# Experts' stage: eight implied waits per tile left out, and one register per tile for its expert

## The chip, the cores and the metric

The kernel runs on one core of a Trainium2 chip. The metric is the device time of one execution in microseconds (us), lower is better. The core has engines that run side by side, each with its own sequencer: TensorE (PE; its weight loads are listed apart as PEld), VectorE (DVE), ScalarE (ACT), GpSimd (POOL) and SyncE (SP, which here only issues DMAs). The engines meet only through semaphores: an instruction can wait until a semaphore has reached a number, and can raise one when it is done. An instruction carries one wait itself; each further wait stands ahead of it as an instruction of its own on that engine's sequencer.

## What is computed

One block of a vision model on `x` of 8 images, 128 channels, 32 x 32 positions, float32: attention within windows of 8 x 8, then a layer of 16 experts, of which each token uses two.

```python
x = x + conv(ln_c(x), wq, bq, wk, bk, wv, bv, wo, bo)   # attention in 8x8 windows
t = to_tokens(x)                                        # 8 x 1024 tokens of 128
t = t + ffn(ln_t(t), wg, w0, w1, wo)
# ffn: the two best of 16 gate logits, a softmax over the two as weights, and for each chosen expert e
#   h = silu(x @ w0[e]) * (x @ w1[e]);  out += weight * (h @ wo[e])     (256 hidden)
```

## The kernel before

The program has three parts, one after the other. The first, up to about 187 us, does the attention and, batch by batch, the choice of experts: each token's row is scattered by an indirect DMA into a table in HBM that is sorted by expert (`rows_first`). A short part in between turns the counts into tables: `row_at`, the first row of each tile of 128 rows, and `exp_at`, the expert that the tile belongs to.

The change lies in the experts' stage. It works through 158 tiles of 128 rows in two passes of 79 (`TL`), the first for each token's best expert, the second for its second best. For tile `t`:

- SP issues the gather of the tile's rows into slot `t % 12` of the ring `xg` (SBUF; called `late` in the profile). From tile 12 of a pass on it waits first until the scatter of the tile twelve back has landed (`y_out`).
- PE turns the rows (`turn_x`, L594) into PSUM; ACT rounds them to `x_hi` (`x_copy`, L758); DVE forms the rest `x_lo` (`x_rest`, L1031).
- PE computes the hidden layer (`hidden`, L601, L602, L604): three matmuls with 512 moving columns, x_hi with w_hi, x_hi with w_lo, x_lo with w_hi. ACT takes the silu of one half (`silu`, L763), DVE multiplies it with the other into `hid` (`product`, L1037).
- PE turns `hid` (`turn_h`, L609, L610), ACT copies it to `hT` (`ht_copy`, L769), and PE multiplies it with the second weight in two float32 matmuls (`down`, L617, L618; each runs as two passes).
- DVE weights the result (`y_gated`, L1046 or L1048), and POOL scatters it by an indirect DMA (L393 or L397), in the first pass into a second table sorted by the second expert, in the second pass into the table of sums.

The order on PE is written out by hand: in step `t` it issues `turn_x(t+1)`, `hidden(t)`, `down(t-2)`, `turn_h(t-1)`. Each buffer between the engines exists twice, so the tile two back must have left it; the second wait in most of these functions (`past(...)`, which leaves a wait with a number of 0 or less out; its instructions carry the line of that helper, L202) says so.

Which expert's weights a matmul reads is an address that PE holds in registers. `load_experts` (L585, in the profile TENSOR_LOAD) fills registers for four tiles by one instruction, in steps `t` with `t % 8` equal to 2 or 6, between `hidden(t)` and `down(t-2)`. Before the change a tile has two registers, one with expert x 512 for `hidden` and one with expert x 256 for `down`; `exp_at` holds both numbers. `expert(t, k)` copies one to a fresh register (`snap`, a MOVE of L589), from which the address operations (FUSED_REGOPS at L601, L617 and L618, ALU_OP at L602) make the addresses.

```python
for t in range(first, end + 2):
    if t + 1 < end:
        turn_x(t + 1)
    if t < end:
        hidden(t)
        if t % GR == 2 or t % GR == 6:
            load_experts(t + 2)
    if first <= t - 2:
        down(t - 2)
    if first <= t - 1 < end:
        turn_h(t - 1)
```

After the second pass a last part reads the table of sums back, turns it and adds it to `x` for the output.

Of the kernel before, what the change touches and what calls it, by code (L numbers as in the profile page):

```python
# [40 lines left out]
def emit(nc, x, wq, bq, wk, bk, wv, bv, wo, bo, wg, w0, w1, w2, out):  # L41
# [27 lines left out]
    with ExitStack() as ctx:  # L69
# [70 lines left out]
        done = sb("done", [E, 2, 2, TL])  # L140
        exp_at = sb("exp_at", [1, 2, TL, 2], I32)
        row_at = sb("row_at", [1, 2, TL], I32)
# [56 lines left out]
        def past(eng, s, v):  # L199

            if v > 0:
                eng.wait_ge(s, v)  # L202
# [200 lines left out]
        def _(pe):  # L403
# [174 lines left out]
            w2_v = w2_sb[:, :, :].rearrange("p e n -> p (e n)")  # L578
            exp_v = exp_at[:, :, :, :].rearrange("a k t n -> a (k t) n")
            expert_of = [pe.alloc_register(f"expert_of_tile{u}_{k}") for u in range(GR) for k in range(2)]  # L580

            def load_experts(t):
                n, u = min(GR // 2, TILES - t), t % GR
                if n > 0:
                    pe.load(expert_of[u * 2:(u + n) * 2],  # L585
                            exp_v[0:1, t:t + n, :].rearrange("p u k -> p (u k)"))

            def expert(t, k):
                return pe.snap(expert_of[t % GR * 2 + k], min_val=0, max_val=(E - 1) * 2 * M // (k + 1))  # L589

            def turn_x(t):
                pe.wait_ge(xg_in[t % XRING], (t // XRING + 1) * 16)
                past(pe, xlo_ok, t - 1)
                pe.transpose(bank[t % 2][:, 0:P], xg[:, t % XRING, XAT:XAT + P], ident[:, :]).then_inc(xgt_ps, 1)  # L594

            def hidden(t):
                at = expert(t, 0)
                pe.wait_ge(xhi_ok, t + 1)
                past(pe, hid_ok, t - 1)
                h, b, w = bank[2 + t % 2][:, :], t % 2, bass.ds(at, 2 * M)  # L600
                pe.matmul(h, x_hi[:, b, :], hi_v[:, w], start=True, stop=False)  # L601
                pe.matmul(h, x_hi[:, b, :], lo_v[:, w], start=False, stop=False)  # L602
                pe.wait_ge(xlo_ok, t + 1)
                pe.matmul(h, x_lo[:, b, :], hi_v[:, w], start=False, stop=True).then_inc(h_ps, 1)  # L604

            def turn_h(t):
                pe.wait_ge(hid_ok, t + 1)
                past(pe, ht_ok, t - 1)
                pe.transpose(bank[4 + t % 2][:, 0:P], hid[:, t % 2, 0:P], ident[:, :])  # L609
                pe.transpose(bank[4 + t % 2][:, P:M], hid[:, t % 2, P:M], ident[:, :]).then_inc(ht_ps, 1)  # L610

            def down(t):
                at = expert(t, 1)
                pe.wait_ge(ht_ok, t + 1)
                past(pe, ye_ok, t - 1)
                y = bank[6 + t % 2][:, 0:D]
                pe.matmul(y, hT[:, t % 2, 0:P], w2_v[:, bass.ds(at, D)], start=True, stop=False)  # L617
                pe.matmul(y, hT[:, t % 2, P:M], w2_v[:, D:][:, bass.ds(at, D)],  # L618
                          start=False, stop=True).then_inc(ye_ps, 1)

            pe.wait_ge(expert_ok, 2)
            pe.wait_ge(row_ok, 1)
# [27 lines left out]
        def _(act):  # L650
# [103 lines left out]

            def x_copy(t):
                act.wait_ge(xgt_ps, t + 1)
                past(act, h_ps, t - 1)
                act.copy(x_hi[:, t % 2, :], bank[t % 2][:, 0:P]).then_inc(xhi_ok, 1)  # L758

            def silu(t):  # L760
                act.wait_ge(h_ps, t + 1)
                past(act, hid_ok, t - 1)
                act.activation(sil[:, t % 2, :], bank[2 + t % 2][:, 0:M], ACT.Silu,  # L763
                               scale=xg[:, t % XRING, RS:RS + 1]).then_inc(sil_ok, 1)

            def ht_copy(t):
                act.wait_ge(ht_ps, t + 1)
                past(act, ye_ps, t - 1)
                act.copy(hT[:, t % 2, :], bank[4 + t % 2][:, 0:M]).then_inc(ht_ok, 1)  # L769
# [18 lines left out]
        def _(dve):  # L788
# [200 lines left out]
            def tables():  # L989
# [14 lines left out]
                for k in range(2):  # L1004
# [3 lines left out]
                    if k == 0:  # L1008
# [6 lines left out]
                                         op0=ALU.mult, op1=ALU.add).then_inc(row_ok, 1)  # L1015
                for n in range(2):
                    dve.tensor_scalar(exp_at[:, :, :, n],
                                      Q[0:1, 64 + 2 * TL:64 + 4 * TL].rearrange("p (k t) -> p k t", k=2),
                                      float(E - 1), float(2 * M // (n + 1)), ALU.min, ALU.mult).then_inc(expert_ok, 1)

# [6 lines left out]

            def x_rest(t):
                dve.wait_ge(xhi_ok, t + 1)
                past(dve, h_ps, t - 1)  # L1030
                dve.tensor_tensor(x_lo[:, t % 2, :], bank[t % 2][:, 0:P], x_hi[:, t % 2, :].bitcast(F32),  # L1031
                                  ALU.subtract).then_inc(xlo_ok, 1)

            def product(t):
                dve.wait_ge(sil_ok, t + 1)
                past(dve, ht_ps, t - 1)
                dve.scalar_tensor_tensor(out=hid[:, t % 2, :], in0=bank[2 + t % 2][:, M:2 * M],  # L1037
# [50 lines left out]
```

## Time and profile before

| | us |
|---|---|
| time, median of 3 runs | 494.96 |
| lowest and highest of them | 493.59, 501.19 |
| the profiled execution's own time | 494.17 |
| its span, first to last instruction | 492.4 |
| busy PE / PEld / DVE / ACT / POOL | 421.2 / 342.0 / 310.8 / 262.1 / 265.8 |

The profile is of one execution; its span is 1.8 us shorter than that execution's time. Busy times are of instructions that work on data; waits, moves, address operations and register loads of the sequencers are not in them, but can be asked for by source line, where they stand under the engine's name with a q (PEldq is PE's sequencer). [...]

### The profile page before, as it was taken

How to read it: one execution, taken by the hardware profiler on the slowest of the kernel's cores; microseconds unless marked ns; L12 is line 12 of the kernel's file. 1: busy time of each engine (PE TensorE's matmuls, PEld its weight loads, DVE VectorE, ACT ScalarE, POOL GpSimd, SP SyncE). 2: the span in 40 equal slices, each digit the busy share in tenths (PEclk: the TensorE clock that was granted, in tenths of full speed). 3: DMA queues.
4: the chain of work that ended last, by engine and by line, in shares of the span. 5: the costliest groups of instructions: out<-in, count | busy, mean ns of one | idle time of the engine just before them, and what ended most of it. 6: DMA issues, size and time to landing. Idle time of an engine off the chain costs nothing.

```text
span 492.4 us, 11313 instructions
## 1 busy us (share of the span) xinstructions
PE 421.2 (86%) x2860; PEld 342.0 (69%) x2860; DVE 310.8 (63%) x1097; ACT 262.1 (53%) x762; POOL 265.8 (54%) x318
## 2 busy tenths in 40 slices
PE   3798799999999511799999999948999999999475
PEld 2577788787878510588888888837888888888353
DVE  1378978898898821366666666634666666666253
ACT  3365477776766110366666666624666666666200
POOL 5059815557555775166666666641666666666400
PEclk9997799999999655799999999986999999999855
DMA  7999996001100115356665445325444444442399
GB/s 250 368 306 173 179 172 218 30 30 46 36 28 29 46 44 134 78 150 173 175 178 150 130 121 135 115 81 136 129 131 131 127 128 132 125 134 80 91 322 302
DMA packets 62275, 68.21 MB, mean 139 GB/s; under 512 B 7556, under 2 KB 52488, under 8 KB 61912
## 3 DMA queue, kind: packets, MB, share of 16 engines
q1 hardware_dynamic: 51248, 43.13, 36.6%
q0 software_dynamic: 8368, 20.03, 11.7%
q10 hardware_dynamic: 2600, 4.33, 2.5%
q8 instruction: 29, 0.48, 0.4%
q14 instruction: 30, 0.25, 0.2%
HBM read 37.03 MB, written 36.65 MB: 150 GB/s over the span
## 4 chain that ended last, share of the span: by engine, by line
PE 78%; DMA 6%; DVE 6%; issue 3%; SPq 2%; POOL 2%; ACT 2%; POOLq 0%; DVEq 0%; ACTq 0%
PE bank L617 9%; PE bank L601 8%; PE bank L604 8%; PE bank L602 8%; PE bank L618 7%; PE bank L498 5%; PE bank L511 4%; PE bank L594 4%; DMA late<-token_sums 4%; PE bank L609 3%; PE bank L610 3%; PE bank L456 3%; PE bank L449 3%; PE bank L443 3%; PE bank L520 2%
## 5 line engine op out<-in xcount | busy, mean ns | idle before, releaser
L1037 DVE SCALAR_TENSOR_TENSOR hid<-bank,late,sil 128x256 f32<-128x256 f32 x158 | 76.5, 484 | 74.8 <-ACT sil L763 74.8
L393 POOL DMA_INDIRECT rows_second<-late x79 | 76.6, 970 | 59.2 <-DVE late L1046 58.6
L397 POOL DMA_INDIRECT token_sums<-late x79 | 76.7, 971 | 57.0 <-DVE late L1048 54.6
L763 ACT ACTIVATE sil<-bank,late 128x256 f32<-128x256 f32 x158 | 75.1, 475 | 45.9 <-PE bank L604 45.9
L385 POOL DMA_INDIRECT rows_first<-rows,slot x64 | 65.0, 1016 | 43.0 <-ACT rows L663 25.2
L769 ACT COPY hT<-bank 128x256 f32<-128x256 f32 x158 | 59.1, 374 | 44.1 <-PE bank L610 43.6
L601 PE MATMUL bank<-w_hi,x_hi 128*128 x158 | 77.0, 488 | 0.0
L617 PEld LDWEIGHTS bank<-w_sb,hT 128*128 128x128 f32 x316 | 48.0, 189 | 41.3 <-issue 41.1
L617 PE MATMUL bank<-w_sb,hT 128*128 x316 | 65.1, 288 | 5.2 <-ACT hT L769 2.2
L1031 DVE TENSOR_TENSOR x_lo<-bank,x_hi 128x128 fp32r<-128x128 f32 x158 | 46.1, 292 | 33.0 <-ACT x_hi L758 32.9
L604 PE MATMUL bank<-w_hi,x_lo 128*128 x158 | 63.6, 402 | 0.0
L602 PE MATMUL bank<-w,x_hi 128*128 x158 | 63.1, 399 | 0.0
L594 PE MATMUL bank<-ident,late 128*128 128x128 f32 x158 | 44.3, 280 | 20.1 <-DMA late<-rows_first 13.5
L618 PE MATMUL bank<-w_sb,hT 128*128 x316 | 61.2, 275 | 0.0
L758 ACT CAST x_hi<-bank 128x128 fp32r<-128x128 f32 x158 | 42.9, 272 | 34.4 <-PE bank L594 34.4
L618 PEld LDWEIGHTS bank<-w_sb,hT 128*128 128x128 f32 x316 | 48.2, 193 | 0.0
L609 PE MATMUL bank<-ident,hid 128*128 128x128 f32 x158 | 43.3, 274 | 0.0
L610 PE MATMUL bank<-ident,hid 128*128 128x128 f32 x158 | 43.2, 274 | 0.0
L594 PEld LDWEIGHTS bank<-ident,late 128*128 128x128 f32 x158 | 22.7, 144 | 22.1 <-DMA late<-rows_first 14.9
L604 PEld LDWEIGHTS bank<-w_hi,x_lo 128*128 128x128 f32 x158 | 30.4, 192 | 7.1
L498 PEld LDWEIGHTS bank<-pT,vo_sb 64*128 64x128 f32 x256 | 26.8, 187 | 9.0 <-ACT pT L691 7.5
L601 PEld LDWEIGHTS bank<-w_hi,x_hi 128*128 128x128 f32 x158 | 30.6, 194 | 0.7 <-issue 0.4
(146 smaller groups left out, 779.5 us busy)
## 6 DMA issues: line engine op xcount, KB each, us to landing
late<-rows_second SPq DMA_DIRECT2D x79, 129.5 KB
late<-rows_first SPq DMA_DIRECT2D x79, 66.5 KB
w<-in_L_ffn_w SPq DMA_DIRECT2D x2, 2048.0 KB, 20.7
late<-token_sums SPq DMA_DIRECT2D x16, 256.0 KB, 4.5
out<-x_sb ACTq DMA_DIRECT2D x16, 256.0 KB, 4.5
rows_second<-nobody_second SPq DMA_DIRECT2D x16, 129.5 KB
nobody_first<-late SPq DMA_DIRECT2D x1, 2061.5 KB, 21.4
x_sb<-in_x SPq DMA_DIRECT2D x1, 2048.0 KB, 12.5
```

Source lines behind the costliest of these rows:

```text
L385: pool.indirect_dma_start(out=xs1_dram, out_offset=bass.IndirectOffsetOnAxis(ap=slot[:, b, j:j + 1], axis=0), in_=rows[:, b, j, :], in_off ...
L393: pool.indirect_dma_start(out=xs2_dram, out_offset=bass.IndirectOffsetOnAxis(ap=xg[:, u, 0:1].bitcast(I32), axis=0), in_=xg[:, u, XAT:XAT ...
L397: pool.indirect_dma_start(out=s_dram, out_offset=bass.IndirectOffsetOnAxis(ap=xg[:, u, TOK:TOK + 1].bitcast(I32), axis=0), in_=xg[:, u, YA ...
L594: pe.transpose(bank[t % 2][:, 0:P], xg[:, t % XRING, XAT:XAT + P], ident[:, :]).then_inc(xgt_ps, 1)
L601: pe.matmul(h, x_hi[:, b, :], hi_v[:, w], start=True, stop=False)
L602: pe.matmul(h, x_hi[:, b, :], lo_v[:, w], start=False, stop=False)
L604: pe.matmul(h, x_lo[:, b, :], hi_v[:, w], start=False, stop=True).then_inc(h_ps, 1)
L617: pe.matmul(y, hT[:, t % 2, 0:P], w2_v[:, bass.ds(at, D)], start=True, stop=False)
L618: pe.matmul(y, hT[:, t % 2, P:M], w2_v[:, D:][:, bass.ds(at, D)], start=False, stop=True).then_inc(ye_ps, 1)
L763: act.activation(sil[:, t % 2, :], bank[2 + t % 2][:, 0:M], ACT.Silu, scale=xg[:, t % XRING, RS:RS + 1]).then_inc(sil_ok, 1)
L769: act.copy(hT[:, t % 2, :], bank[4 + t % 2][:, 0:M]).then_inc(ht_ok, 1)
L1037: dve.scalar_tensor_tensor(out=hid[:, t % 2, :], in0=bank[2 + t % 2][:, M:2 * M], scalar=xg[:, t % XRING, RS:RS + 1], in1=sil[:, t % 2, :] ...
```

## The change

Three things change in the experts' stage, and nothing in the arithmetic on data or in the order of the instructions that do it.

- The second wait of `turn_x`, `hidden` and `turn_h` on PE, of `x_copy`, `silu` and `ht_copy` on ACT, and of `x_rest` and `product` on DVE is left out: eight per tile. Each is implied by waits that stand earlier on the same engine or on an engine that it waits for. The second wait of `down` (for `ye_ok`) stays. In the program PE has 340 separate waits for 808, ACT 121 for 589, DVE 12 for 324.
- `exp_at` holds one number per tile, expert x 256. A load fills four registers, one for each tile. `hidden` copies the register once, keeps the copy for `down` of the same tile, which comes two steps later, and gets its own address as this number times two in the weights' columns (`M // D`). PE has 158 MOVEs for 316.
- DVE writes the table of experts by one operation, not two, and PE waits for one.

```diff
--- before.py
+++ after.py
@@ -138,7 +138,7 @@
         nt_i = sb("nt_i", [E, 2, 2], I32)
         nt_f = sb("nt_f", [E, 3, 2])
         done = sb("done", [E, 2, 2, TL])
-        exp_at = sb("exp_at", [1, 2, TL, 2], I32)
+        exp_at = sb("exp_at", [1, 2, TL], I32)
         row_at = sb("row_at", [1, 2, TL], I32)
 
 
@@ -576,27 +576,25 @@
             hi_v = w_hi[:, :, :].rearrange("p e n -> p (e n)")
             lo_v = w_lo.rearrange("p e n -> p (e n)")
             w2_v = w2_sb[:, :, :].rearrange("p e n -> p (e n)")
-            exp_v = exp_at[:, :, :, :].rearrange("a k t n -> a (k t) n")
-            expert_of = [pe.alloc_register(f"expert_of_tile{u}_{k}") for u in range(GR) for k in range(2)]
+            exp_v = exp_at[:, :, :].rearrange("a k t -> a (k t)")
+            expert_of = [pe.alloc_register(f"expert_of_tile{u}") for u in range(GR)]
+            weights_at = {}
 
             def load_experts(t):
                 n, u = min(GR // 2, TILES - t), t % GR
                 if n > 0:
-                    pe.load(expert_of[u * 2:(u + n) * 2],
-                            exp_v[0:1, t:t + n, :].rearrange("p u k -> p (u k)"))
-            def expert(t, k):
-                return pe.snap(expert_of[t % GR * 2 + k], min_val=0, max_val=(E - 1) * 2 * M // (k + 1))
+                    pe.load(expert_of[u:u + n], exp_v[0:1, t:t + n])
 
             def turn_x(t):
                 pe.wait_ge(xg_in[t % XRING], (t // XRING + 1) * 16)
-                past(pe, xlo_ok, t - 1)
                 pe.transpose(bank[t % 2][:, 0:P], xg[:, t % XRING, XAT:XAT + P], ident[:, :]).then_inc(xgt_ps, 1)
 
             def hidden(t):
-                at = expert(t, 0)
+                weights_at[t] = pe.snap(expert_of[t % GR], min_val=0, max_val=(E - 1) * 2 * D)
+                at = weights_at[t] * (M // D)
                 pe.wait_ge(xhi_ok, t + 1)
-                past(pe, hid_ok, t - 1)
                 h, b, w = bank[2 + t % 2][:, :], t % 2, bass.ds(at, 2 * M)
                 pe.matmul(h, x_hi[:, b, :], hi_v[:, w], start=True, stop=False)
                 pe.matmul(h, x_hi[:, b, :], lo_v[:, w], start=False, stop=False)
@@ -604,13 +602,13 @@
                 pe.matmul(h, x_lo[:, b, :], hi_v[:, w], start=False, stop=True).then_inc(h_ps, 1)
 
             def turn_h(t):
                 pe.wait_ge(hid_ok, t + 1)
-                past(pe, ht_ok, t - 1)
                 pe.transpose(bank[4 + t % 2][:, 0:P], hid[:, t % 2, 0:P], ident[:, :])
                 pe.transpose(bank[4 + t % 2][:, P:M], hid[:, t % 2, P:M], ident[:, :]).then_inc(ht_ps, 1)
 
             def down(t):
-                at = expert(t, 1)
+                at = weights_at.pop(t)
                 pe.wait_ge(ht_ok, t + 1)
                 past(pe, ye_ok, t - 1)
                 y = bank[6 + t % 2][:, 0:D]
@@ -618,7 +616,7 @@
                 pe.matmul(y, hT[:, t % 2, P:M], w2_v[:, D:][:, bass.ds(at, D)],
                           start=False, stop=True).then_inc(ye_ps, 1)
 
-            pe.wait_ge(expert_ok, 2)
+            pe.wait_ge(expert_ok, 1)
             pe.wait_ge(row_ok, 1)
             pe.wait_ge(e2_in, 2 * 16)
             pe.wait_ge(e_lo, E)
@@ -753,19 +751,19 @@
             act.preload_act_table(ACT.Silu)
 
             def x_copy(t):
                 act.wait_ge(xgt_ps, t + 1)
-                past(act, h_ps, t - 1)
                 act.copy(x_hi[:, t % 2, :], bank[t % 2][:, 0:P]).then_inc(xhi_ok, 1)
 
             def silu(t):
                 act.wait_ge(h_ps, t + 1)
-                past(act, hid_ok, t - 1)
                 act.activation(sil[:, t % 2, :], bank[2 + t % 2][:, 0:M], ACT.Silu,
                                scale=xg[:, t % XRING, RS:RS + 1]).then_inc(sil_ok, 1)
 
             def ht_copy(t):
                 act.wait_ge(ht_ps, t + 1)
-                past(act, ye_ps, t - 1)
                 act.copy(hT[:, t % 2, :], bank[4 + t % 2][:, 0:M]).then_inc(ht_ok, 1)
 
             for first in (0, TL):
@@ -1013,10 +1011,9 @@
                                          in0=Q[0:1, 64:64 + 2 * TL].rearrange("p (k t) -> p k t", k=2),
                                          scalar=float(P), in1=iota_r[:, :].unsqueeze(1).to_broadcast([1, 2, TL]),
                                          op0=ALU.mult, op1=ALU.add).then_inc(row_ok, 1)
-                for n in range(2):
-                    dve.tensor_scalar(exp_at[:, :, :, n],
-                                      Q[0:1, 64 + 2 * TL:64 + 4 * TL].rearrange("p (k t) -> p k t", k=2),
-                                      float(E - 1), float(2 * M // (n + 1)), ALU.min, ALU.mult).then_inc(expert_ok, 1)
+                dve.tensor_scalar(exp_at[:, :, :],
+                                  Q[0:1, 64 + 2 * TL:64 + 4 * TL].rearrange("p (k t) -> p k t", k=2),
+                                  float(E - 1), float(2 * D), ALU.min, ALU.mult).then_inc(expert_ok, 1)
 
             dve.wait_ge(made_s, CONST0)
             for i in range(FIRST, PERIODS):
@@ -1026,14 +1023,14 @@
             tables()
 
             def x_rest(t):
                 dve.wait_ge(xhi_ok, t + 1)
-                past(dve, h_ps, t - 1)
                 dve.tensor_tensor(x_lo[:, t % 2, :], bank[t % 2][:, 0:P], x_hi[:, t % 2, :].bitcast(F32),
                                   ALU.subtract).then_inc(xlo_ok, 1)
 
             def product(t):
                 dve.wait_ge(sil_ok, t + 1)
-                past(dve, ht_ps, t - 1)
                 dve.scalar_tensor_tensor(out=hid[:, t % 2, :], in0=bank[2 + t % 2][:, M:2 * M],
                                          scalar=xg[:, t % XRING, RS:RS + 1], in1=sil[:, t % 2, :],
                                          op0=ALU.mult, op1=ALU.mult).then_inc(hid_ok, 1)
```

(Lines that only became blank or were blank are left out.)

On PE the row of instructions stays, and the waits in it change. Here is one step of the loop with a register load, before, from the third hidden matmul of one tile to that of the next; ISA is a fused address operation, and the waits that an instruction has, its own and the separate ones ahead of it, stand in brackets:

```order
L604 MATMUL bank<-w_hi,x_lo 128x512 [waits xlo_ok]
L585 TENSOR_LOAD exp_at
L617 ISA [waits ye_ok,ht_ok]
L617 MATMUL bank<-w_sb,hT 128x128
L618 ISA
L618 MATMUL bank<-w_sb,hT 128x128
L609 MATMUL bank<-ident,hid 128x128 [waits ht_ok,hid_ok]
L610 MATMUL bank<-ident,hid 128x128
L594 MATMUL bank<-ident,late 128x128 [waits xlo_ok,xg_in8]
L601 ISA [waits hid_ok,xhi_ok]
L601 MATMUL bank<-w_hi,x_hi 128x512
L602 REGISTER_ALU
```

The same step after the change (the lines are numbered two lower from here on, TENSOR_LOAD one higher):

```order
L602 MATMUL bank<-w_hi,x_lo 128x512 [waits xlo_ok]
L586 TENSOR_LOAD exp_at
L615 ISA [waits ye_ok,ht_ok]
L615 MATMUL bank<-w_sb,hT 128x128
L616 ISA
L616 MATMUL bank<-w_sb,hT 128x128
L607 MATMUL bank<-ident,hid 128x128 [waits hid_ok]
L608 MATMUL bank<-ident,hid 128x128
L591 MATMUL bank<-ident,late 128x128 [waits xg_in8]
L599 ISA [waits xhi_ok]
L599 MATMUL bank<-w_hi,x_hi 128x512
L600 REGISTER_ALU
```

Three waits are gone between one `down` and the next hidden layer. The rows do not show MOVEs; before, one stood ahead of the wait of L617 and one ahead of that of L601, after, only the latter.

On ACT one tile's three instructions before:

```order
L758 CAST x_hi<-bank 128x128 [waits h_ps,xgt_ps]
L763 ACTIVATE sil<-bank,late 128x256 [waits hid_ok,h_ps]
L769 COPY hT<-bank 128x256 [waits ye_ps,ht_ps]
L758 CAST x_hi<-bank 128x128 [waits h_ps,xgt_ps]
L763 ACTIVATE sil<-bank,late 128x256 [waits hid_ok,h_ps]
```

and after, where each keeps the wait for the matmul or transpose whose result it reads:

```order
L756 CAST x_hi<-bank 128x128 [waits xgt_ps]
L761 ACTIVATE sil<-bank,late 128x256 [waits h_ps]
L767 COPY hT<-bank 128x256 [waits ht_ps]
L756 CAST x_hi<-bank 128x128 [waits xgt_ps]
L761 ACTIVATE sil<-bank,late 128x256 [waits h_ps]
```

DVE changes in the same way at L1031 and L1037.

## Rows read from the trace of the kernel before

**Rows 1.** Page, busy us (share), instructions; chain that ended last, share by engine.
```profile
PE   421.2 (86%) x2860; PEld 342.0 (69%) x2860; DVE 310.8 (63%) x1097; ACT 262.1 (53%) x762; POOL 265.8 (54%) x318
...
PE 78%; DMA 6%; DVE 6%; issue 3%; SPq 2%; POOL 2%; ACT 2%; POOLq 0%; DVEq 0%; ACTq 0%
```
**Rows 2.** Windows: length, busy PE, PEld, DVE, ACT, POOL, clock, DMA share, GB/s.
```profile
200.00:322.00 122.00, 119.98 (x765) 98.04 (x766) 78.47 (x230) 78.37 (x232) 71.75 (x74) 0.99 0.51 142
...
334.00:461.00 127.00, 124.27 (x789) 102.04 (x789) 80.56 (x236) 80.22 (x236) 75.39 (x78) 0.98 0.43 122
```
**Rows 3.** Timeline of PE, 301.5 to 311: start us, us, engine, line, operation.
```profile
301.58 0.40 PE L604 MATMUL bank<-w_hi,x_lo 128*128 x1
...
302.82 0.39 PE L602 MATMUL bank<-w,x_hi 128*128 x1
303.05 0.40 PE L604 MATMUL bank<-w_hi,x_lo 128*128 x1
303.29 0.38 PE L617 MATMUL bank<-w_sb,hT 128*128 x2
...
304.52 0.39 PE L604 MATMUL bank<-w_hi,x_lo 128*128 x1
...
306.11 0.39 PE L602 MATMUL bank<-w,x_hi 128*128 x1
306.33 0.40 PE L604 MATMUL bank<-w_hi,x_lo 128*128 x1
...
310.76 0.40 PE L604 MATMUL bank<-w_hi,x_lo 128*128 x1
```
**Rows 4.** Timeline of PEld, 303 to 306.3; idle us before, and what ended it.
```profile
303.18 0.30 PEld L617 LDWEIGHTS bank<-w_sb,hT 128*128 128x128 f32 x2 [0.16 <-issue]
...
305.00 0.30 PEld L617 LDWEIGHTS bank<-w_sb,hT 128*128 128x128 f32 x2 [0.51 <-issue]
```
**Rows 5.** Line L604, each pass: count, ns min/median/max, first and last start us.
```profile
L604 PE MATMUL bank<-w_hi,x_lo x75: 388/397/400, 206.6 to 321.8; 128*128 x75
...
L604 PE MATMUL bank<-w_hi,x_lo x75: 388/397/400, 342.4 to 457.2; 128*128 x75
```
**Rows 6.** Line L585: steady part of each pass, load at 304.1, last load.
```profile
L585 PEldq TENSOR_LOAD <-exp_at x18: 587/590/764, 210.6 to 316.6; - x18
...
L585 PEldq TENSOR_LOAD <-exp_at x18: 332/590/593, 346.4 to 452.3; - x18
...
L585 PEldq TENSOR_LOAD <-exp_at x1: 592/592/592, 304.1 to 304.1; - x1
...
L585 PEldq TENSOR_LOAD <-exp_at x1: 332/332/332, 452.3 to 452.3; - x1
```
**Rows 7.** Timeline of PEld, 451.3 to 453.3: the weight load after the last load.
```profile
452.97 0.30 PEld L617 LDWEIGHTS bank<-w_sb,hT 128*128 128x128 f32 x2 [0.25 <-issue]
```
**Rows 8.** Lines L617, L618, L202 and L589: PE's sequencer, 303 to 305.
```profile
L617 PEldq FUSED_REGOPS  x1: 37/37/37, 303.1 to 303.1; - x1
...
L618 PEldq FUSED_REGOPS  x1: 51/51/51, 303.2 to 303.2; - x1
...
L202 PEldq EVENT_SEMAPHORE  x3: 51/51/51, 303.3 to 303.7; - x3
...
L589 PEldq MOVE  x1: 29/29/29, 304.7 to 304.7; - x1
...
L202 PEldq EVENT_SEMAPHORE  x1: 51/51/51, 304.8 to 304.8; - x1
...
L617 PEldq FUSED_REGOPS  x1: 37/37/37, 304.9 to 304.9; - x1
```
**Rows 9.** Page, costliest groups: busy us, mean ns, idle before, releaser.
```profile
L769 ACT COPY hT<-bank 128x256 f32<-128x256 f32 x158 | 59.1, 374 | 44.1 <-PE bank L610 43.6
```
**Rows 10.** Page, costliest groups; and SP's waits: us, times, longest.
```profile
L594 PE MATMUL bank<-ident,late 128*128 128x128 f32 x158 | 44.3, 280 | 20.1 <-DMA late<-rows_first 13.5
...
SPq L294 <- DMA token_sums<-late: 63.0, 53, 3.3
```

## The prediction

> **What bounds the kernel now.** I read the views in this order: busy time and the chain that ended last, the busy time by stretch, the experts' stage tile by tile on TensorE, and last the sequencer's own instructions, which the page does not count as busy. The chain that ended last lies on PE for 78%, and PE is the busiest engine [rows 1]. [...] So each pass ends when PE has issued its tiles, and what counts is how long one tile takes on PE.
>
> That time is not even. Take the start of the third hidden matmul (L604) as the mark of a tile. From 301.58 to 304.52 there are two tiles of 1.47 us, from 306.33 to 310.76 three of 1.48; the one between, 304.52 to 306.33, takes 1.81 [rows 3]. I call the first kind plain. In a plain tile the weight load of L617 starts 0.13 us after the start of L604 (303.05 to 303.18) and PE's weight loads idled 0.16 us before it. In the long tile it starts 0.48 after (304.52 to 305.00), having idled 0.51, and the profile names no semaphore for it but "issue" [rows 4]: it is the sequencer that was late, by 0.35 us.
>
> Why is in the sequencer's rows. At 304.1 PE's sequencer begins a TENSOR_LOAD of 592 ns, the load of eight registers that `load_experts` makes every fourth tile [rows 6]. Behind it stand a MOVE at 304.7, a wait at 304.8 and the address operations of L617 at 304.9, and the weight load follows at 305.00 [rows 8]. In the steady part there are 18 such loads in each pass, with medians of 590 ns [rows 6].
>
> How much that costs in all: from 206.6 to 321.8 us stand 75 tiles, from 342.4 to 457.2 another 75 [rows 5]. That is 115.2 and 114.8 us over 74 steps each. With a plain tile of 1.473 us (between the 1.47 and the 1.477 above) the steps would take 109.0 each, so the excess is 6.2 + 5.8 = **12.0 us** over 36 loads, 0.33 us for each, which agrees with the one tile read above. With 1.470 it is 12.4, with 1.477 11.4.
>
> **The change part by part.**
> *One register per tile.* A load now fills four registers, not eight. The trace has one such load: the last one, for two tiles of two registers each, took 332 ns instead of 590 [rows 6], so 0.26 us less. The MOVE behind the load (the second `snap`, L589 for `down`) goes too. Its own record is 29 ns, but MOVE, wait and address operations stand 0.1 us apart though their records are 29, 51 and 37 ns [rows 8]; so it is worth between 0.03 and 0.1 us. Together 0.29 to 0.36 us against a lateness of 0.35.
>
> [...]
>
> *The waits.* Three of PE's four separate waits per tile go (for `xlo_ok`, `hid_ok`, `ht_ok` of older tiles). All three stand in the sequencer between the address operations of L617 at 303.1 and the load at 304.1: three waits of 51 ns, 303.3 to 303.7 [rows 8]. Without them the load starts earlier by 3 x 0.05 to 3 x 0.1, 0.15 to 0.3 us. That the sequencer may run ahead follows from the order: what is left ahead of the load are a wait for `xhi_ok` and the ones on matmuls, of work done a tile earlier.
>
> Both together make the load's end 0.44 to 0.66 us earlier, against 0.35 late. So I expect no stall: at the price of each at its floor 0.09 us are left over. What is late next is then the wait of the weight load for `ht_ok`, the copy of hT on ACT (374 ns, which itself waits for PE's L610, 43.6 us in all [rows 9]), as in the plain tiles; it comes 0.13 us after L604, when the array is still busy with L604, so a long tile becomes a plain one.
>
> *In the plain tiles* the same waits and MOVEs go, and I cost that at nothing: the matmul of L617 starts 0.24 us after L604 (303.05 to 303.29), against 0.23 and 0.22 from L602 to L604 (302.82 to 303.05, 306.11 to 306.33) with the queue full [rows 3]. The array covers the sequencer there. If not, 0.01 us per tile is to be had, 1.6 us over 158.
>
> *The address arithmetic.* One fused operation on PE (L599 after) now multiplies the held number by two and gives three results, not two; L618 with three takes 51 ns, L617 with two 37 [rows 8]. 14 ns on 158 tiles are 2.2 us if they were on the path. They stand behind the removed waits, which give 51 ns or more each, so I take nothing.
>
> *ACT, DVE and the tables.* Three waits per tile on ACT and two on DVE go, and one DVE operation before the stage. ACT's hT copy already waits for PE L610 [rows 9], and both engines have a third of the time idle [rows 2], which hides them; cost nothing. The first load and the shorter table lie under the wait for the first gather (PE idle 13.5 us before L594 [rows 10]), nothing too. No DMA and no instruction that works on data is moved.
>
> *Sum.* The profiled execution took 494.17 us with a span of 492.4, and 494.17 - 12.0 = **482.2**. It is 0.8 us under the median of the runs shown, 494.96, which holds one run of 501.19; I predict from the profile's own time. One load at the start of the first pass lies outside the 36; it could add 0.3.
>
> **The rivals.**
> *A. The load still stalls a little.* In the one tile with a four-register load the weight load idled 0.25 us instead of 0.16 [rows 7], so it was 0.09 late, with the waits and the MOVE still there. If the sequencer does not gain its lead from the removed waits, because something else paces it ahead of the load, 36 x 0.09 = 3.2 us stay, or 36 x 0.06 = 2.2 with the MOVE taken out at its floor of 0.03: 484.4 to 485.4. Against it: the three waits do stand in the row of instructions ahead of the load.
>
> *B. The gather ring becomes the bound.* SP already waits for the scatter of the tile twelve back before it issues a gather, 53 times for 63.0 us in the second pass, and PE waited for a gather only at the two starts [rows 10]. So today PE sets the ring's pace and SP follows. Twelve tiles will pass in 17.7 us, not 12 x 1.555 = 18.7, one microsecond less. If the ring had less than that to spare, about half of the gain would come back: 488. Against: three plain tiles in a row run at 1.47 without a wait. The rows do not show the margin, so it keeps a chance.
>
> *C. The plain tiles get shorter too.* If the 0.01 us per tile above is the sequencer's, 482.2 - 1.6 = 480.6. [...]
>
> *D. Slower: the address multiplication costs.* Its place is the fused operation of L599, ahead of the first hidden matmul of each of 158 tiles. It decides only if a product costs the sequencer more than the waits it replaces plus the lead; from about 0.08 us per tile on the path (12.0 / 158) it eats the whole gain, at 0.1 the kernel takes 482.2 + 15.8 = 498.0. The row with three results, 51 ns [rows 8], speaks against it.
>
> **How the numbers follow.** My forecast has 0.70, with a range of its own of 481.2 to 484; A has 0.16, B 0.05, C 0.07, D 0.02. A measurement of this kernel tells about 2% from no change, and 2% under 494.96 is 485.06. Under it lie the forecast, C and some 0.09 of A: faster 0.70 + 0.07 + 0.09 = 0.86. Within 2% lie the rest of A and B: 0.12. D is counted as slower, 0.02. For 8 in 10 the range goes from C's end, 480.3, to A's, 485.5; with the median of before 0.8 above the profile's time it also holds my sum made against the median, 483.0. The predicted time is 482.2.
>
> **What would show it.** In the profile after, the loads of four registers should take about 332 ns, and the tiles that follow them should be 1.47 us apart like the others, 75 tiles in some 109 us. The idle time before the weight load of `down` should fall from 0.51 to 0.16 in the tiles with a load, or below where the sequencer leads. If it shows 0.25 there, A is right. If PE waits for gathers in the middle of a pass, B. If plain tiles fall under 1.465 us, C; if the first hidden matmul is late in every tile, D. The stages before 200 and after 461 us should keep their length; a gain or loss there would mean that my sum hit by luck.

## The result

The change makes the kernel faster by 2.6%: 482.74 us (median) against 495.65, ratio 0.9744 with a 95% interval of 0.9718 to 0.9771. The profiled execution took 483.00 us, its span 480.5 us, against 494.17 and 492.4 before. The forecast was 482.2, with a range of 480.3 to 485.5.

The page after, busy time by engine; the columns are those of [rows 1]:

```profile
PE   411.2 (86%) x2860; PEld 341.7 (71%) x2860; DVE 310.1 (65%) x1096; ACT 262.0 (55%) x762; POOL 265.9 (55%) x318
```

These counts add up to 7896 of the 9906 instructions in the profile after, and to 7897 of 11313 in the one before; the others are the sequencers' own: waits, moves, address operations, register loads and DMA issues. Of PE's separate waits at L202 the profile holds 275 after and 743 before, 468 fewer, as many as are gone from the program.

The work on data is the same in every engine's count but for the one table operation on DVE. PE's busy time falls by 10 us with the same 2860 matmuls, because a matmul's record goes on past the start of the next one, and so reached into the stall: before, the records of L602 and L604 are 0.39 to 0.40 us long where the next matmul starts 0.22 to 0.24 later, and the third hidden matmul of the long tile stands as busy from 304.52 to 304.91 [rows 3], with the next matmul at 305.01.

The third hidden matmul (now L602) in each pass, as in [rows 5]: count, ns min/median/max, first and last start.

```profile
L602 PE MATMUL bank<-w_hi,x_lo x74: 392/398/398, 206.7 to 314.1; 128*128 x74
...
L602 PE MATMUL bank<-w_hi,x_lo x76: 392/398/398, 334.6 to 444.9; 128*128 x76
```

In the first pass 107.4 us stand over 73 steps, in the second 110.3 over 75: 1.471 us per tile in both. Seventy-four such steps are 108.9 us, where they were 115.2 and 114.8 [rows 5], so the two passes lost 6.3 + 5.9 = 12.2 us. That is the whole change: 492.4 - 12.2 = 480.2, and the span is 480.5.

Tile by tile, the timelines of PE and PEld after, with a load of registers in this stretch (columns as in [rows 3] and [rows 4]):

```profile
296.43 0.40 PE L602 MATMUL bank<-w_hi,x_lo 128*128 x1
...
297.90 0.40 PE L602 MATMUL bank<-w_hi,x_lo 128*128 x1
...
299.14 0.39 PE L600 MATMUL bank<-w,x_hi 128*128 x1
299.37 0.40 PE L602 MATMUL bank<-w_hi,x_lo 128*128 x1
...
300.85 0.40 PE L602 MATMUL bank<-w_hi,x_lo 128*128 x1
```

```profile
298.03 0.30 PEld L615 LDWEIGHTS bank<-w_sb,hT 128*128 128x128 f32 x2 [0.17 <-issue]
299.50 0.30 PEld L615 LDWEIGHTS bank<-w_sb,hT 128*128 128x128 f32 x2 [0.17 <-issue]
300.97 0.30 PEld L615 LDWEIGHTS bank<-w_sb,hT 128*128 128x128 f32 x2 [0.17 <-issue]
```

All steps are 1.47 or 1.48, and the weight load of `down` idles 0.17 us in each of them, where a tile with a load had 0.51 [rows 4]. PE's sequencer around that load, by source line (as in [rows 8]), and the loads of the steady part of each pass (as in [rows 6]):

```profile
L586 PEldq TENSOR_LOAD <-exp_at x1: 375/375/375, 298.5 to 298.5; - x1
...
L202 PEldq EVENT_SEMAPHORE  x1: 51/51/51, 299.1 to 299.1; - x1
...
L615 PEldq FUSED_REGOPS  x1: 42/42/42, 299.4 to 299.4; - x1
...
L599 PEldq FUSED_REGOPS  x1: 46/46/46, 298.3 to 298.3; - x1
```

```profile
L586 PEldq TENSOR_LOAD <-exp_at x18: 331/397/611, 210.2 to 310.3; - x18
...
L586 PEldq TENSOR_LOAD <-exp_at x18: 327/331/538, 339.8 to 439.8; - x18
```

The load begins at 298.5, 0.9 us ahead of its tile's third hidden matmul (299.37); before it was 0.4 (304.1 to 304.52 [rows 3, 6]). It ends near 298.9, the wait for `ye_ok` is through at 299.1, and the address operations of L615 then stand until 299.4 for `ht_ok`. Before, they ran at 304.9, behind a load that was still busy when the third hidden matmul began. The sequencer is now early, and waits. What it waits for is ACT's copy of hT, which ends at 299.37:

```profile
299.00 0.37 ACT L767 COPY hT<-bank 128x256 f32<-128x256 f32 x1 [0.19 <-PE bank L608]
```

### The profile page after: what moved, and what is told of

Read it like the earlier page. It is cut to its first block, busy times and chain, and to the rows that moved or that the text cites. A ratio compares the mean times of both kernels' runs of the same rounds, so it can differ in the third digit from the quotient of the medians.

```text
span 480.5 us, 9906 instructions
## 1 busy us (share of the span) xinstructions
PE 411.2 (86%) x2860; PEld 341.7 (71%) x2860; DVE 310.1 (65%) x1096; ACT 262.0 (55%) x762; POOL 265.9 (55%) x318
## 4 chain that ended last, share of the span: by engine, by line
PE 77%; DMA 7%; DVE 6%; SPq 3%; POOL 2%; issue 2%; ACT 2%; POOLq 0%; DVEq 0%; ACTq 0%
PE bank L602 8%; PE bank L599 8%; PE bank L600 8%; PE bank L615 7%; PE bank L616 7%; PE bank L498 5%; DMA late<-token_sums 4%; PE bank L511 4%; PE bank L591 4%; PE bank L607 4%; PE bank L608 4%; PE bank L456 3%; PE bank L449 3%; PE bank L443 3%; PE bank L520 2%
## 5 line engine op out<-in xcount | busy, mean ns | idle before, releaser
L599 PE MATMUL bank<-w_hi,x_hi 128*128 x158 | 76.7, 486 | 0.0
L615 PEld LDWEIGHTS bank<-w_sb,hT 128*128 128x128 f32 x316 | 47.5, 189 | 29.5 <-issue 29.3
L602 PE MATMUL bank<-w_hi,x_lo 128*128 x158 | 63.7, 403 | 0.0
L615 PE MATMUL bank<-w_sb,hT 128*128 x316 | 61.6, 276 | 2.2 <-ACT hT L767 2.2
L600 PE MATMUL bank<-w,x_hi 128*128 x158 | 63.3, 400 | 0.0
L616 PE MATMUL bank<-w_sb,hT 128*128 x316 | 61.3, 276 | 0.0
L607 PE MATMUL bank<-ident,hid 128*128 128x128 f32 x158 | 43.3, 274 | 0.0
L602 PEld LDWEIGHTS bank<-w_hi,x_lo 128*128 128x128 f32 x158 | 30.4, 192 | 6.9
L600 PEld LDWEIGHTS bank<-w,x_hi 128*128 128x128 f32 x158 | 31.0, 196 | 0.0
## 6 DMA issues: line engine op xcount, KB each, us to landing
x_sb<-in_x SPq DMA_DIRECT2D x1, 2048.0 KB, 12.9
```

## The experiments

**The theory.** Call it the cover: PE's sequencer runs ahead of the array (the part of TensorE that multiplies) by some time, and a load of registers costs only what sticks out beyond that lead. Either half of the change should then do nearly the whole of it, and what a load costs should not go by its registers but by where it ends. The rivals: that the shorter load alone did it, that the waits alone did it, that each register or wait has a price that adds up, or that the waits on ACT and DVE had a part.

**1. The waits alone.** The kernel before, without the eight waits:

```diff
 def turn_x(t):
     pe.wait_ge(xg_in[t % XRING], (t // XRING + 1) * 16)
-    past(pe, xlo_ok, t - 1)
```
(and so in `hidden`, `turn_h`, `x_copy`, `silu`, `ht_copy`, `x_rest`, `product`; two registers per tile stay)

> The kernel before with its eight second waits per tile left out, and still two registers per tile (loads of eight registers, about 590 ns, two MOVEs per tile). Theory of the cover (the load costs only what sticks out beyond the sequencer's lead): three waits less ahead of the load let it begin about 0.4 us earlier; in the kernel after it begins 0.9 us ahead of the third hidden matmul (298.5 to 299.4), before 0.4 us (304.1 to 304.5). A load of 0.59 and three more instructions of 0.1 each then end at about that matmul, where the wait for hT falls anyway. So the waits alone give nearly all of the gain: 482 to 485 us beside about 495, ratio 0.973 to 0.98, and the tile with a load takes 1.47 to 1.52 us. Rival (the registers did it: the waits were hidden beside other work): about 495, ratio 1.00, the tile with a load stays at 1.80. Between them, if the prediction's prices of 0.05 to 0.1 us per wait are right: 0.05 to 0.2 us are left of 0.35 per load, 485 to 490.

Measured: 482.24 us, ratio 0.9713 (0.9677 to 0.975). The loads in the first pass, and the third hidden matmul in the middle of it:

```profile
L585 PEldq TENSOR_LOAD <-exp_at x18: 592/672/939, 210.7 to 311.7; - x18
...
L602 PE MATMUL bank<-w_hi,x_lo x64: 388/397/403, 216.0 to 309.6; 128*128 x64
```

The loads are as long as before or longer, and the tile is down to 93.6 / 63 = 1.486 us from 1.557 (115.2 / 74 [rows 5]). The waits alone give all that can be told apart from the whole change.

**2. The registers alone.** The kernel after, with the eight waits put back:

```diff
 def turn_x(t):
     pe.wait_ge(xg_in[t % XRING], (t // XRING + 1) * 16)
+    past(pe, xlo_ok, t - 1)
```
(and so in the other seven)

> The kernel after with all eight waits per tile put back: one register per tile, loads of four registers, one MOVE per tile. Theory of the cover: the load begins where it did before, 0.4 to 0.46 us ahead of the third hidden matmul, and takes 0.33 us with one MOVE less behind it; what sticks out is 0 to 0.1 us per load, so 483 to 486 us beside 495, ratio 0.975 to 0.982, the tile with a load 1.47 to 1.57. Rival (the waits did it): 491 to 495, ratio over 0.99. Second rival (the two parts add up, each with a share of the 12 us by its own saving, here 0.29 to 0.36 of the 0.44 to 0.66): 486 to 489.

Measured: 483.57 us, ratio 0.973 (0.9686 to 0.9774).

```profile
L586 PEldq TENSOR_LOAD <-exp_at x17: 327/330/402, 212.5 to 307.4; - x17
...
L604 PE MATMUL bank<-w_hi,x_lo x64: 395/397/401, 216.0 to 309.3; 128*128 x64
```

93.3 / 63 = 1.481 us per tile: the same again. So the two halves do not add up (two times 13 us would be 26), and neither is *the* cause: there were 0.33 us per load to remove, and each half alone removes nearly all of it (1.486 and 1.481 against 1.471 leave 0.06 and 0.04 us per load, four tiles).

**3. The waits on ACT and DVE alone.** The kernel before without the three waits on ACT and two on DVE, as in 1; PE as before.

> The kernel before with only the three waits per tile on ACT and the two on DVE left out; PE as before. Theory of the cover: nothing of this lies on the path, 494 to 496 us, ratio 0.997 to 1.003, and PE's idle time before L617's weight load stays at 0.51 in tiles with a load. Rival (the waits on ACT delay hT, for which PE's weight load waits): faster by up to 158 x 0.02 to 0.05 us, 487 to 492.

Measured: 496.57 us, ratio 1.0037 (1.0011 to 1.0062).

```profile
L604 PE MATMUL bank<-w_hi,x_lo x61: 388/397/402, 216.1 to 309.9; 128*128 x61
```

93.8 / 60 = 1.563 us per tile, the long tiles still there. These five waits gave nothing. The 0.4% upward is clear of its interval (executions of the kernel before, taken beside it, go from 493.47 to 497.21), and I give it no cause.

**4. A load issued twice: a miss.** Meant to make each load of the kernel before 0.59 us longer:

```diff
-                    pe.load(expert_of[u * 2:(u + n) * 2],
-                            exp_v[0:1, t:t + n, :].rearrange("p u k -> p (u k)"))
+                    for again in range(2):
+                        pe.load(expert_of[u * 2:(u + n) * 2],
+                                exp_v[0:1, t:t + n, :].rearrange("p u k -> p (u k)"))
```

> The kernel before with each load of registers issued twice, the same values into the same registers. Theory of the cover: before, the load already sticks out, so a second one of 0.59 us sticks out whole, 36 loads x 0.59 to 0.65 = 21 to 23 us more: 516 to 518, ratio 1.043 to 1.047. Rival (the long tile is not the load's own time but something that goes with it, as a fetch or a dependence once per load): much less, under 505.

Measured: 494.65 us, ratio 0.9992 (0.996 to 1.0024). The trace says why:

```profile
L586 PEldq TENSOR_LOAD <-exp_at x40: 336/590/783, 189.4 to 454.6; - x40
```

There are 40 loads, as many as before: of two loads that fill the same registers the first is never read, and the built program does not hold it. This is the kernel before once more, so it decides nothing between the theories; it shows only how closely the kernel repeats itself. Experiment 5 is the dose done so that it stays in.

**5. Longer loads in the kernel before.** One load of sixteen registers in place of eight, half of them read by nobody:

```diff
+            unused = [pe.alloc_register(f"unused{u}") for u in range(GR)]
 ...
-                    pe.load(expert_of[u * 2:(u + n) * 2],
-                            exp_v[0:1, t:t + n, :].rearrange("p u k -> p (u k)"))
+                    more = GR // 2 if n + GR // 2 <= TILES - t else 0
+                    pe.load(expert_of[u * 2:(u + n) * 2] + unused[0:more * 2],
+                            exp_v[0:1, t:t + n + more, :].rearrange("p u k -> p (u k)"))
```

> The kernel before, its loads filling sixteen registers, the eight of the next four tiles and eight that nothing reads. From 332 ns for four registers and 590 for eight a register costs 64.5 ns, sixteen 1.11 us. Theory of the cover: before, the load already sticks out, so each nanosecond more sticks out whole: 36 x 0.52 = 18.6 us more, about 514 beside 495.5. Rival (the long tile has a fixed cost per load that the registers do not set): under 500.

Measured: 513.58 us, 17.9 more than the 495.65 of the kernel before (expected 18.6); ratio 1.0326 (1.0204 to 1.0449).

```profile
L588 PEldq TENSOR_LOAD <-exp_at x16: 1102/1104/1283, 210.7 to 311.9; - x16
...
L607 PE MATMUL bank<-w_hi,x_lo x57: 388/397/399, 215.1 to 309.5; 128*128 x57
```

Sixteen registers take 1104 ns, as the line through 332 and 590 says. Where the load already sticks out, each nanosecond more is on the path: 17.9 us over 36 loads are 0.50 us of the 0.51 that a load became longer. There are only two executions, but the tiles say the same: 94.4 / 56 = 1.686 us against 1.557, times four 0.52.

**6 and 7. Longer loads in the kernel after.** Four registers that are read, and eight (experiment 6, the diff) or twelve (experiment 7) that are not:

```diff
+            unused = [pe.alloc_register(f"unused{u}") for u in range(8)]
 ...
-                    pe.load(expert_of[u:u + n], exp_v[0:1, t:t + n])
+                    more = 8 if n + 8 <= TILES - t else 0
+                    pe.load(expert_of[u:u + n] + unused[0:more], exp_v[0:1, t:t + n + more])
```

> The same with twelve registers, 0.85 us by the same price. Theory of the cover: ends about at the third hidden matmul and is 0.1 us late, 36 x 0.1 = 3.7 us more, 485 to 488. Rival (each register costs): 36 x 0.52 = 18.6 us more, 501. Second rival: 483.

> The kernel after, its loads filling sixteen registers, twelve of which nothing reads. Theory of the cover: the load begins 0.87 us ahead of the third hidden matmul and ends 0.24 behind it; with 0.25 us for the wait, the address operations and the start of the weight load it is 0.36 later than in a plain tile, 36 x 0.36 = 13 us more, about 496; tiles with a load take 1.8 us. Rival (each register costs its 64.5 ns wherever it stands): 36 x 0.77 = 28 us more, 511. Second rival (without the waits the sequencer is far enough ahead to hide any of these loads): 483.

Measured: 488.97 us with twelve registers, 498.03 with sixteen, against 482.74 with four: 6.2 and 15.3 us more. Loads and third hidden matmul, first with twelve, then with sixteen:

```profile
L588 PEldq TENSOR_LOAD <-exp_at x17: 849/907/1078, 210.6 to 308.4; - x17
...
L604 PE MATMUL bank<-w_hi,x_lo x62: 395/397/402, 216.0 to 309.2; 128*128 x62
```

```profile
L588 PEldq TENSOR_LOAD <-exp_at x17: 1102/1169/1286, 209.9 to 312.2; - x17
...
L604 PE MATMUL bank<-w_hi,x_lo x59: 396/397/402, 215.7 to 308.6; 128*128 x59
```

A price per register would have given 501 and 511, a sequencer far ahead 483 for both. The cover's 485 to 488 and 496 are each missed by about a microsecond or two, in one direction. In part that is because the loads of the first pass are longer than the price says (907 ns in the median where 850 were reckoned, 1169 where 1104 were). The last four registers cost 9.1 us, 0.25 us per load, which is their own 0.26: past the edge of the cover the whole length counted. Below it the loads of four registers, 397 ns in the median of the first pass and 331 in that of the second, cost nothing: 1.471 us per tile in both.

**The lead itself.** The cover can also be read from the sequencer's rows. In a plain tile the address operations of `down` stand for `ht_ok`, so they start later behind the wait for `ye_ok` than the 0.11 us that they need where nothing holds them (304.8 to 304.9 [rows 8]). A plain tile before, whose address operations run at 303.1 [rows 8], and one after:

```profile
L202 PEldq EVENT_SEMAPHORE  x1: 51/51/51, 302.8 to 302.8; - x1
...
L202 PEldq EVENT_SEMAPHORE  x1: 51/51/51, 297.0 to 297.0; - x1
...
L615 PEldq FUSED_REGOPS  x1: 42/42/42, 297.9 to 297.9; - x1
```

What is over the 0.11 is time that the sequencer has to spare. In the median of the plain tiles of the first pass it is 0.32 us before, 0.41 with the registers' half alone, 0.69 with the waits' half alone and 0.79 after. In the lead the savings do add up, then; in the time they do not. Before, a load with the step to the next instruction adds 0.66 us, 0.34 more than there is to spare, and that is the excess per load. In the kernel after, loads of twelve and sixteen registers add 0.97 and 1.23, so 0.18 and 0.44 should be late; the tiles, 93.2 / 61 = 1.528 and 92.9 / 58 = 1.602 us against 1.471, give 0.23 and 0.52 per load, a little more.

**8. More, shorter loads before.** Loads for two tiles in every second step, four registers each, with the waits and both MOVEs:

```diff
-                n, u = min(GR // 2, TILES - t), t % GR
+                n, u = min(2, TILES - t), t % GR
 ...
-                        if t % GR == 2 or t % GR == 6:
+                        if t % 2 == 0:
                             load_experts(t + 2)
```
(with one more load at the start)

> The kernel before, with all its waits and two registers per tile, but a load of four registers for two tiles in every second step instead of eight for four: the same registers in all, in 79 loads. Theory of the cover: each load of 332 ns sticks out by the 0.07 to 0.09 us that the last load of the kernel before showed, some 74 of them 5 to 7 us, so 6 of the 12 us come back: 488 to 491. Rival (the cost goes by the registers loaded): about 495 or, with a fixed cost per load, up to 500.

Measured: 488.25 us, ratio 0.9817 (0.969 to 0.9944).

```profile
L585 PEldq TENSOR_LOAD <-exp_at x36: 328/331/455, 206.8 to 312.9; - x36
...
L604 PE MATMUL bank<-w_hi,x_lo x63: 388/397/402, 214.9 to 308.8; 128*128 x63
```

93.9 / 62 = 1.515 us per tile. The same registers are loaded, in twice as many instructions, and more than half of the 12 us comes back, because each piece sticks out by only (1.515 - 1.471) x 2 = 0.09 us. The row of the last load of the kernel before [rows 7] had said 0.09.

**9. A matmul less.** What bounds the tile now? The kernel after without x_hi with w_lo:

```diff
                 pe.matmul(h, x_hi[:, b, :], hi_v[:, w], start=True, stop=False)
-                pe.matmul(h, x_hi[:, b, :], lo_v[:, w], start=False, stop=False)
                 pe.wait_ge(xlo_ok, t + 1)
```

> The kernel after without the second of the three hidden matmuls (x_hi with w_lo), which leaves the correction by the low part of the weights out: 0.23 us less of TensorE's work per tile. It asks what bounds the plain tile now. If the array does: the tiles take 1.24 us, 158 x 0.23 = 36 us less, about 447. If the loop through ACT's copy of hT does (transposes of one step, their copy on ACT, the weight load of the next step), which the trace after shows within 0.01 us of the array: the tiles stay at 1.46 to 1.48, 480 to 484. In between, ACT (1.12 us of work a tile) or POOL (0.97 us) bound at 1.25 to 1.4.

Measured: 482.37 us, ratio to the kernel before 0.9754 (0.9698 to 0.981): not faster at all than the kernel after. Its third hidden matmul, and a window with its length and the busy time of PE, PEld, DVE, ACT and POOL, the clock, the DMA share and GB/s:

```profile
L601 PE MATMUL bank<-w_hi,x_lo x65: 386/397/398, 215.7 to 309.8; 128*128 x65
...
215.00:310.00 95.00, 95.00 (x585) 69.34 (x583) 66.97 (x195) 65.41 (x195) 62.80 (x65) 1.00 0.56 159
```

The tile is 94.1 / 64 = 1.470 us, and the profile still counts PE as busy for the whole 95 us. A piece of its timeline:

```profile
302.02 0.27 PE L607 MATMUL bank<-ident,hid 128*128 128x128 f32 x1
...
302.33 0.37 ACT L766 COPY hT<-bank 128x256 f32<-128x256 f32 x1 [0.42 <-PE bank L607]
...
302.83 0.30 PEld L614 LDWEIGHTS bank<-w_sb,hT 128*128 128x128 f32 x2 [0.40 <-issue]
```

```profile
L614 PEldq FUSED_REGOPS  x1: 42/42/42, 302.7 to 302.7; - x1
```

A sixth of PE's time per tile is gone (0.23 of 1.471 us), and PE simply waits: its weight loads idle 0.40 us before `down` instead of 0.17. ACT's copy of hT starts when the turn (L607) is done, ends at 302.70, and the address operations that carry the wait for `ht_ok` run right then. The turn of one step, the copy on ACT, the weight load of the next step and PE's matmuls up to the next turn form a loop, and that loop alone takes 1.470 us. The view names "issue" there, since the wait stands in a sequencer's instruction; the copy's end beside it tells what it is.

**10. The same with the loop opened.** The second turn goes ahead of `down`:

```diff
-                    if first <= t - 2:
-                        down(t - 2)
                     if first <= t - 1 < end:
                         turn_h(t - 1)
+                    if first <= t - 2:
+                        down(t - 2)
```

> The kernel after without x_hi with w_lo (the correction by the low part of the weights is left out), and with turn_h(t-1) issued ahead of down(t-2) instead of behind it, so that ACT's copy of hT has down(t-2) as cover too. Theory of the loop (turn_h, copy on ACT, weight load of the next down set the tile at 1.47 us): the turn comes 0.44 us earlier, ACT's silu of the tile is then what the copy stands behind; third matmul to silu 0.44, silu 0.47, copy 0.37 and 0.13 to the weight load give 1.29 us per tile, 483 - 158 x 0.18 = 454, between 446 and 462. If the loop is not what bounds: still 480 to 484.

Measured: 455.81 us, ratio 0.919 (0.9148 to 0.9233). Third hidden matmul in the first pass, then PEld's waits in it (us in total, times, longest):

```profile
L601 PE MATMUL bank<-w_hi,x_lo x69: 387/397/402, 215.5 to 303.5; 128*128 x69
```

```profile
PEld bank L606 <- DVE hid L1033: 15.0, 63, 0.4
```

88.0 / 68 = 1.294 us per tile, where 1.29 was expected: the loop through hT was what held the tile in experiment 9. Who holds it now is not whom I had reckoned: the turn waits for `hid` from DVE, not `down` for the copy behind silu. The four terms of the expectation add up to 1.41 besides, not to 1.29, so that the number itself came true is luck; that the tile gets shorter once the loop is opened is not.

**11. All the work, loop opened.** The same edit on the kernel after, nothing left out.

> The kernel after with all its work and turn_h(t-1) ahead of down(t-2). It asks whether the array alone would be faster than the 1.471 us of a plain tile when the loop through hT is longer than it need be. Theory (loop and array end within 0.01 us of each other): 1.46 to 1.47 us, 481 to 483, not to be told from the kernel after. [...] A worse order (hid not ready in time for the turn): over 485.

Measured: 482.38 us, ratio 0.9743 (0.9672 to 0.9815), the same as the kernel after (482.74).

```profile
L602 PE MATMUL bank<-w_hi,x_lo x65: 390/394/401, 215.5 to 309.7; 128*128 x65
```

94.2 / 64 = 1.472 us per tile. PEld's waits tell that the loop is open: here its idle time before L615 in the whole run,

```profile
PEld bank L615 <- issue: 0.5, 2, 0.3
```

and in the kernel after that of the stretch from 215 to 310 alone:

```profile
PEld bank L615 <- issue: 11.0, 65, 0.2
```

So the array by itself takes 1.472 us too. The plain tile has two bounds that lie within 0.01 us of each other, and one has to move both to gain anything.

**12. A shorter ring.** `XRING = 8` in place of 12 in the kernel after.

> The kernel after with a ring of 8 gathered tiles, not 12. It asks how much the ring had to spare (rival B of the prediction). If the ring of twelve had over 5.9 us to spare (four tiles of 1.47 us), nothing changes: 482 to 484. If it was near its limit already (a spare of 1 us), each round of 8 tiles lacks 4.9 us, 0.6 us per tile over some 140 tiles: 560 to 575. By the landings of the profile (POOL's scatter 2.3 to 2.8 us, the gather 2.1) and three to four tiles of 1.47 us from the turn of a tile to its result, the loop takes 12 to 13 us, for which 8 tiles are 0 to 1.3 us too few: 483 to 505.

Measured: 509.8 us, ratio 1.0309 (1.0257 to 1.036).

```profile
L602 PE MATMUL bank<-w_hi,x_lo x57: 388/396/401, 215.5 to 309.0; 128*128 x57
```

PEld now waits for gathers in the middle of the pass, which it did not with twelve (its waits from 215 to 310):

```profile
PEld bank L591 <- DMA late<-rows_first: 7.6, 16, 1.2
```

93.5 / 56 = 1.670 us per tile, eight of which are 13.4 us: the time from a gather's issue to that of the next into the same slot. It is a little longer than the 12 to 13 that I had put together from landings, and so the time lies above the 483 to 505 expected. Twelve tiles of 1.471 us are 17.7, so the ring of twelve has 4.3 us to spare.

## Why the prediction was right

*What bounds, and the excess.* It holds. PE fills the passes after the change too: it is busy for 114.11 of 115 us from 200 to 315 and for 117.00 of 117 from 329 to 446, both at a granted clock of 0.98 of full speed. The excess of 12.0 us over 36 loads was there to be had, and 12.2 went from the two passes (the medians are 12.9 apart, 11.4 to 14.0 by the interval). The other stages kept their length to within half a microsecond, so the sum did not hit by luck.

*The registers' price.* It holds: 332 ns for four and 590 for eight, and 849 at the least for twelve and 1104 in the median for sixteen (experiments 5 and 6). Removing 0.29 to 0.36 us was put at just about the lateness, and experiment 2 shows that it is. One sign did not come: the loads of the first pass after the change took 397 ns in the median, not 332. Those 0.07 us lay inside the lead and cost nothing.

*The waits' price* was too low. I took 0.05 to 0.1 us each; the sequencer's spare time grows by 0.37 us with three waits less (0.32 to 0.69), some 0.12 each. By my price the waits alone would have left 0.05 to 0.2 us of the 0.35; experiment 1 left 0.06. The record of a wait tells less than half of that: 51 ns stand for 0.12 us of the sequencer. The forecast did not hang on it, since with the shorter load already the low price was enough.

*That both together overdo it* was in the sum (0.44 to 0.66 against 0.35); experiments 1 and 2 show it from both sides.

*What is late next.* The wait for `ht_ok`, as written. But "the array covers" was only half of it: experiment 9 shows that this wait alone holds the tile at 1.471 us, and experiment 11 that the array does so as well. The sum did not feel the difference, as the two are equal. Had a plan gone on from PE's 119.98 busy us of 122 [rows 2] to taking work off PE, it would have gained nothing.

*Rival A* (0.09 us left per load) is out: the weight load idles 0.17 in tiles with and without a load. *Rival B*, the ring, has 4.3 us to spare, by experiment 12, and needed 1.0. *Rival C*: a plain tile went from 1.473 to 1.471, nothing to speak of. From L600 to L602 it still takes 0.23 us (299.14 to 299.37, at a granted clock of 1.00 from 215 to 310 us), and in experiment 11, where nothing but the array is left, the tile is 1.472 us. *Rival D*: the address operation at L599 takes 46 ns, earlier than anything waits for it.

## What to carry to other kernels

Before pricing an instruction of a sequencer, ask how far ahead of its engine the sequencer runs there. Here 0.07 us more inside that lead cost nothing (397 ns for 331 per load), and beyond it 0.50 of 0.51 us counted (experiment 5); the halves of the change gave 13.5 and 12.2 us alone, both together 12.9. So several small savings in one place may be worth no more than one of them. Look for it where a tile in four is longer than the others and the view names no semaphore. And an engine that looks busy all the time need not be the only bound: leave a piece of its work out once, and see whether the time moves (here it did not, and PE was counted as busy for 95.00 of 95 us all the same).

## What the runs showed of the hardware that I had not expected

- A load of registers on PE took 332, 590, 849 and 1104 ns for 4, 8, 12 and 16 registers (the kernel before for the first two, experiments 6 and 5 for the others), which is about 75 ns and 64.5 ns for each register.
- The same load takes longer in some places. In the kernel after it took 331 to 611 ns in the first pass, median 397, and 331 in the median in the second; in experiment 1 loads of eight took 592 to 939 with a median of 672. With the waits put back (experiment 2) the median is 330 in the first pass too. What they meet there I did not try, and it stays open.
- One separate wait on PE took about 0.12 us of its lead here, though its record is 51 ns: three waits less raised the spare time from 0.32 to 0.69 us (experiment 1) and from 0.41 to 0.79 (experiment 2 to the kernel after). On ACT and DVE, where the records are 17 and 21 ns, five such waits per tile cost nothing in the time: 496.57 us without them against 495.74 beside it (experiment 3).
- In experiment 9 PE is counted as busy for 95.00 of 95 us although its weight loads idle 0.40 us ahead of L614. The records of the matmuls cover the wait: that of the third hidden matmul goes from 302.47 to 302.87, and the next one starts at 302.84.
